# Product-key memory: exponents of a chunk from one pass of 120 rows, moving tiles spread by DMA

## The edit

The parts of the scores are laid out so that one pass of 120 rows (3 parts of 32 rows of one side, 3 parts of 8 rows of the other) gives the exponents of a chunk; 16 different moving tiles serve the 32 chunks. The turned parts are written to DRAM and read back into the 16 tiles by SyncE's queue, part of them copied 8 times. There are four turns an item instead of six, in chunks 16 to 22. GpSimd's split waits for the ranks of its item too. The order of the table's rows, which the host lays out, follows the new chunks.

```diff
-        pick_a, pick_b = s.sb("pick_a", [P, P], BF16), s.sb("pick_b", [P, 8, P], BF16)
+        pick_e = s.sb("pick_e", [120, 2, P], BF16)
...
-        src_a, src_d = s.sb("src_a", [TP, TILES, P], BF16), s.sb("src_d", [TP, TILES, 2, KEYS], BF16)
-        src_b = s.sb("src_b", [TP, TILES, 4, 112], BF16)
-        mov_a = [s.sb(f"mov_a{p}", [P, TK], BF16) for p in range(2)]
+        parts, src_d = s.sb("parts", [TP, TILES, 3, P], BF16), s.sb("src_d", [TP, TILES, 2, KEYS], BF16)
+        staged = s.sb("staged", [P, 3, TK], BF16)
         mov_d = [s.sb(f"mov_d{p}", [P, TK], BF16) for p in range(2)]
-        mov_b = [s.sb(f"mov_b{p}", [P, 4, TK], BF16) for p in range(2)]
+        mov_e = [s.sb(f"mov_e{p}", [120, 8, 2, TK], BF16) for p in range(2)]
+        firsts = nc.dram_tensor("me_firsts", (2, 3, 32, TK), BF16).ap()
+        seconds = nc.dram_tensor("me_seconds", (8, 3, 8, TK), BF16).ap()
...
+            def spread_scores(m, b):
+
+                sp.wait_ge(block_kept, 4 * m + 3)
+                for part in range(3):
+                    sp.dma_start(firsts[:, part], staged[0:KEYS, part, :]).then_inc(scattered, 16)
+                for part in range(3):
+                    sp.dma_start(seconds[:, part], staged[KEYS:P, part, :]).then_inc(scattered, 16)
+                sp.wait_ge(scattered, 96 * m + 96)
+                for half in range(2):
+                    sp.dma_start(mov_e[b % 2][0:96, :, half, :],
+                                 firsts[half].rearrange("a i t -> (a i) t").unsqueeze(1).to_broadcast([96, 8, TK])) \
+                        .then_inc(spread, 16)
+                    sp.dma_start(mov_e[b % 2][96:120, :, half, :], seconds.rearrange("g a x t -> (a x) g t")) \
+                        .then_inc(spread, 16)
...
+            def body(h, more=True):
+
+                for b in range(BLOCKS):
+                    if more and b == BLOCKS - 1:
+                        pieces(h + 1, (0, 1))
+                    if b < BLOCKS - 1 or more:
+                        spread_scores(BLOCKS * h + b + 1, b + 1)
+                    if more and b == BLOCKS - 1:
+                        pieces(h + 1, (2, 3))
+                if more:
+                    sp.wait_ge(q_made, BLOCKS * (h + 1))
+                    projections(h + 1)
+                    sp.wait_ge(out_made, 2 * BLOCKS * (h + 1))
+                    outputs(h + 1)
...
-                mine, quarters = sims[parity], [TP, TILES, 4, 16]
-                wide = [TP, TILES, KEYS]
+                mine = sims[parity]
+                part = [parts[:, :, i, :] for i in range(3)]
+                lo, hi = slice(0, KEYS), slice(KEYS, P)
                 pool.wait_ge(z_ready, m + 1)
-                reach(pool, block_made, 6 * m)
+                reach(pool, block_made, 4 * m)
+                pool.wait_ge(ranked, m + 1)
                 st.done(nc.gpsimd.tensor_tensor(shift[:], lowest[:], log_total[:], ALU.subtract))
-                st.then(nc.gpsimd.tensor_copy(src_a[:, :, 0:KEYS], mine[:, :, 0, :]))
-                st.done(nc.gpsimd.tensor_tensor(rest0[:], mine[:, :, 0, :], src_a[:, :, 0:KEYS], ALU.subtract))
-                st.then(nc.gpsimd.tensor_tensor(moved[:], mine[:, :, 1, :], bc(shift[:].unsqueeze(2), wide), ALU.add))
+                st.then(nc.gpsimd.tensor_copy(part[0][:, :, lo], mine[:, :, 0, :]))
+                st.done(nc.gpsimd.tensor_tensor(rest0[:], mine[:, :, 0, :], part[0][:, :, lo], ALU.subtract))
+                st.then(nc.gpsimd.tensor_tensor(moved[:], mine[:, :, 1, :],
+                                                bc(shift[:].unsqueeze(2), [TP, TILES, KEYS]), ALU.add))
                 pool.sem_inc(waited_p, 1)
-                st.done(nc.gpsimd.tensor_copy(src_a[:, :, KEYS:P], rest0[:]))
-                st.then(nc.gpsimd.tensor_copy(src_b[:, :, :, 64:80], moved[:].rearrange("p t (q i) -> p t q i", q=4)))
-                st.done(nc.gpsimd.tensor_tensor(src_b[:, :, :, 0:64], bc(rest0[:].unsqueeze(2), [TP, TILES, 4, KEYS]),
-                                                bc(src_a[:, :, KEYS:P].unsqueeze(2), [TP, TILES, 4, KEYS]),
-                                                ALU.subtract))
-                st.then(nc.gpsimd.tensor_tensor(rest1[:].rearrange("p t (q i) -> p t q i", q=4),
-                                                moved[:].rearrange("p t (q i) -> p t q i", q=4),
-                                                src_b[:, :, :, 64:80], ALU.subtract))
+                st.done(nc.gpsimd.tensor_copy(part[1][:, :, lo], rest0[:]))
+                st.then(nc.gpsimd.tensor_copy(part[0][:, :, hi], moved[:]))
+                st.done(nc.gpsimd.tensor_tensor(part[2][:, :, lo], rest0[:], part[1][:, :, lo], ALU.subtract))
+                st.then(nc.gpsimd.tensor_tensor(rest1[:], moved[:], part[0][:, :, hi], ALU.subtract))
                 pool.sem_inc(waited_p, 1)
-                st.then(nc.gpsimd.tensor_copy(src_b[:, :, :, 80:96], rest1[:].rearrange("p t (q i) -> p t q i", q=4)))
-                nc.gpsimd.tensor_tensor(src_b[:, :, :, 96:112], rest1[:].rearrange("p t (q i) -> p t q i", q=4),
-                                        src_b[:, :, :, 80:96], ALU.subtract).then_inc(split_ready, 1)
+                st.then(nc.gpsimd.tensor_copy(part[1][:, :, hi], rest1[:]))
+                nc.gpsimd.tensor_tensor(part[2][:, :, hi], rest1[:], part[1][:, :, hi], ALU.subtract) \
+                    .then_inc(split_ready, 1)
                 pool.wait_ge(split_ready, m + 1)
...
-                if c % 8 == 0:
-                    pe.wait_ge(block_kept, 6 * m + 2 + c // 8)
+                if c == 0:
+                    pe.wait_ge(spread, 64 * m + 64)
                 reach(pe, exped, k - 1)
-                nc.tensor.matmul(e_bank[:, c % 2, 0:TK], pick_a[:], mov_a[b % 2][:], start=True, stop=False)
-                nc.tensor.matmul(e_bank[:, c % 2, 0:TK], pick_b[0:112, c % 8, :], mov_b[b % 2][0:112, c // 8, :],
-                                 start=False, stop=True).then_inc(e_made, 1)
+                nc.tensor.matmul(e_bank[:, c % 2, 0:TK], pick_e[:, c % 2, :], mov_e[b % 2][:, c // 4, c // 2 % 2, :],
+                                 start=True, stop=True).then_inc(e_made, 1)
...
-                    if part == 0:
-                        rows, src = P, src_a[:, t, :]
-                    elif part == 5:
-                        rows, src = P, src_d[:, t].rearrange("p s k -> p (s k)")
-                    else:
-                        rows, src = 112, src_b[:, t, part - 1, :]
-                    ins = nc.tensor.matmul(dst[0:rows, TP * t:TP * t + TP], src, eye[:], start=True, stop=True)
+                    src = parts[:, t, part, :] if part < 3 else src_d[:, t].rearrange("p s k -> p (s k)")
+                    ins = nc.tensor.matmul(dst[:, TP * t:TP * t + TP], src, eye[:], start=True, stop=True)
                 ins.then_inc(block_made, 1)
...
-                if blocks and 16 <= c < 28 and c % 2 == 0:
+                if blocks and 16 <= c < 24 and c % 2 == 0:
...
             def keep_block(m, b, part, src):
+                act.wait_ge(block_made, 4 * m + part + 1)
                 if part == 0:
-                    rows, dst = P, mov_a[b % 2][:]
-                elif part == 5:
-                    rows, dst = P, mov_d[b % 2][:]
-                else:
-                    rows, dst = 112, mov_b[b % 2][0:112, part - 1, :]
-                act.wait_ge(block_made, 6 * m + part + 1)
-                nc.scalar.copy(dst, src[0:rows, 0:TK]).then_inc(block_kept, 1)
+                    reach(act, scattered, 96 * m)
+                dst = staged[:, part, :] if part < 3 else mov_d[b % 2][:]
+                nc.scalar.copy(dst, src[:, 0:TK]).then_inc(block_kept, 1)
...
-    out["memory"] = memory.reshape(8, 32, P, 2 * C).transpose(0, 2, 1, 3)
+    out["memory"] = memory.reshape(8, 8, 2, 4, 2, 32, 2 * C).transpose(0, 3, 5, 1, 4, 2, 6).reshape(8, P, 32, 2 * C)
```

More of the change, by code:

```diff
@@ L1412, in memory_attention @@
         wq_in, wo_in = s.sem("wq_in"), s.sem("wo_in")
+        scattered, spread = s.sem("scattered"), s.sem("spread")
         e_made, d_made, exped, masked, used = (s.sem(n) for n in ("e_made", "d_made", "exped", "masked", "used"))
@@ L1442, in outputs, with pieces @@
                 sp.dma_start(wo[:], A["L1_ffn_Wo"][bass.ds(h, 1)].rearrange("h d c -> (h d) c")).then_inc(wo_in, 16)
+            def spread_scores(m, b):
[11 more added lines that the diff above has]
+                        .then_inc(spread, 16)
+            def pieces(h, two):
+                for p in two:
+                    sp.wait_ge(used, CHUNKS * BLOCKS * h - CHUNKS + 8 * p + 8)
+                    table_piece(h, p)
+            def body(h, more=True):
[11 more added lines that the diff above has]
+                    outputs(h + 1)
             for p in range(4):
@@ L1447, in _ @@
             outputs(0)
[L1448 to L1455, removed]
+            spread_scores(0, 0)
+            with sp.Fori(0, HEADS - 1) as h:
+                body(h)
```

(42 more changed lines are left out.)

## The computation

```python
HEADS, NUM_KEYS, PK_TOPK, FINAL_TOPK = 8, 64, 16, 16
sim = jnp.einsum('pbnhd,pkhd->pbnhk', q, pk_keys)            # two sides of 64 scores
scores, idx = jax.lax.top_k(sim, PK_TOPK)
index = idx[0][..., :, None] + 64 * idx[1][..., None, :]      # flattened to 256
score = scores[0][..., :, None] + scores[1][..., None, :]     # flattened to 256
final_scores, pk_idx = jax.lax.top_k(score, FINAL_TOPK)
final_indices = jnp.take_along_axis(index, pk_idx, axis=-1)
kv_scores = jax.nn.softmax(final_scores, axis=-1)
...
k = jnp.einsum('bnhk,bnhkd->bnhd', kv_scores, keys_table[ind])    # 4096 rows a head
v = jnp.einsum('bnhk,bnhkd->bnhd', kv_scores, values_table[ind])
sim = jnp.where(causal, jnp.einsum('bihd,bjhd->bhij', q, k), neg)
out = jnp.einsum('bhij,bjhd->bhid', jax.nn.softmax(sim, axis=-1), v)
return out.transpose(0, 2, 1, 3).reshape(b, n, HEADS * DIM) @ Wo
```

## Where the time went without the edit

| what | before |
|---|---|
| median of 3 runs (lowest to highest) | 7114.36 us (7106.7 to 7115.19) |
| the profiled execution: its time, its span | 7114.61 us, 7112.8 us |
| mean granted clock of TensorE over the span | 0.827 |
| starts of L1520 (exponent pass), first and last | 2059.7 us, 5737.7 us |
| window 4000 to 4440 us: busy PE / DVE / ACT / POOL | 435.48 / 341.35 / 204.96 / 73.76 us, clock 0.99 |
| window 4900 to 5340 us: busy PE / DVE / ACT / POOL | 440.00 / 351.87 / 207.35 / 73.40 us, clock 1.00 |
| matmuls of a turn of src_b (L1559), 3500 to 3958 us | 124, busy 11.7 us |
| DMA over the span | 36.29 MB, mean 5 GB/s |

### One profiled run, no edit

The page is one execution under the profiler, slowest core; times in us unless marked ns, Lnnn a source line. Parts: engine busy times, 40 slices in busy tenths (PEclk is TensorE's granted clock), DMA queues, the critical chain, the costliest instruction groups (busy, mean ns, idle before and its releaser), DMA issues. The chain is left out here.

```text
span 7112.8 us, 111585 instructions
## 1 busy us (share of the span) xinstructions
PE 5569.4 (78%) x34553; PEld 3201.6 (45%) x34553; DVE 5162.5 (73%) x13435; ACT 2476.5 (35%) x5808; POOL 1419.0 (20%) x1111
## 2 busy tenths in 40 slices
PE   2433333344659999999999999999999978977868
PEld 1100013222534444444444444444444458866767
DVE  8798998655668777777777787877777745546653
ACT  3312110000224444444444444444444432323333
POOL 2242330477021111111112111111111100002000
PEclk6555555577769999999999999999999965568979
DMA  0000000000000000000000000000000000000000
GB/s 6 2 0 0 0 0 17 3 5 4 2 14 1 4 10 1 14 1 1 13 1 13 1 1 14 1 4 11 1 13 1 1 9 4 4 7 5 0 11 6
DMA packets 38646, 36.29 MB, mean 5 GB/s; under 512 B 29234, under 2 KB 32244, under 8 KB 37748
## 3 DMA queue, kind: packets, MB, share of 16 engines
q1 hardware_dynamic: 28916, 27.72, 1.4%
q0 software_dynamic: 9216, 2.08, 0.5%
HBM read 28.35 MB, written 1.43 MB: 4 GB/s over the span
## 5 line engine op out<-in xcount | busy, mean ns | idle before, releaser
L1538 PE MATMUL me_kv<-me_weight,me_table 128*128 128x484 f32 x4096 | 2081.8, 590 | 17.8 <-DVE me_weight L1818 10.2
L1818 DVE SCALAR_TENSOR_TENSOR me_weight<-me_d_bank,me_raw 128x484 f32<-128x484 f32 x2048 | 1348.7, 659 | 767.0 <-issue 377.5
L1715 ACT ACTIVATE me_raw<-me_e_bank 128x484 f32<-128x484 f32 x2048 | 1174.0, 573 | 1543.2 <-PE me_e_bank L1521 1529.1
L1538 PEld LDWEIGHTS me_kv<-me_weight,me_table 128*128 128x128 f32 x4096 | 694.3, 190 | 231.4 <-issue 88.7
L1520 PE MATMUL me_e_bank<-me_mov_a,me_pick_a 128*128 128x484 bf16 x2048 | 756.0, 369 | 14.1 <-ACT me_raw L1715 9.6
L1521 PE MATMUL me_e_bank<-me_mov_b,me_pick_b 112*128 112x484 bf16 x2048 | 759.8, 371 | 0.0
L1529 PE MATMUL me_d_bank<-me_mov_d,me_pick_d 128*128 128x484 bf16 x2048 | 755.6, 369 | 0.3 <-DVE me_weight L1818 0.3
L605 PE MATMUL ma_banks<-ma_bc_parts,ma_pick 96*128 96x484 bf16 x512 | 229.0, 603 | 489.9 <-DVE ma_state L764 414.6
L1488 POOL TENSOR_TENSOR me_shift<-me_lowest,me_log_total 121x4 f32<-121x4 f32 x64 | 13.7, 215 | 2956.2 <-ACT me_log_total L1740 2956.2
L1521 PEld LDWEIGHTS me_e_bank<-me_mov_b,me_pick_b 112*128 112x128 bf16 x2048 | 200.5, 98 | 634.0 <-issue 634.0
L1827 DVE TENSOR_TENSOR me_match<-me_code,me_step 121x2048 int16<-121x2048 int16 x256 | 419.0, 1637 | 0.1
(11 more groups left out here) (642 smaller groups left out, 9461.5 us busy)
## 6 DMA issues: line engine op xcount, KB each, us to landing
me_table<-in_memory SPq DMA_DIRECT2D x32, 512.0 KB, 3.8
gw_src_rows<-src_table,gw_src_at POOLq DMA_INDIRECT x144, 2.4
gw_dst_rows<-dst_table,gw_dst_at POOLq DMA_INDIRECT x144, 2.3
gt_dst_i<-in_L_ffn_edge_index SPq DMA_DIRECT2D x1, 1024.0 KB, 5.1
gt_src_i<-in_L_ffn_edge_index SPq DMA_DIRECT2D x1, 1024.0 KB, 7.4
re_plain<-in_L_ffn_W SPq DMA_DIRECT2D x2, 512.0 KB
pw_xT<-in_xT SPq DMA_DIRECT2D x1, 1000.0 KB, 4.6
out<-h SPq DMA_DIRECT2D x1, 968.0 KB
```

Of the source, the lines that this page charges most:

```text
L1538: ins = nc.tensor.matmul(kv[:, b % 2, 0:TK], table[:, c, :], weight[:, c % 4, :], start=(c == 0), stop=(c == CHUNKS - 1))
L1715: nc.scalar.activation(raw[:, c % 4, :], e_bank[:, c % 2, 0:TK], ACT.Exp).then_inc(exped, 1)
L1818: nc.vector.scalar_tensor_tensor(out=weight[:, c % 4, :], in0=d_bank[:, c % 2, 0:TK], scalar=15.5, in1=raw[:, c % 4, :], op0=ALU.is_le, op ...
```

## Measured

Slower: a run takes 3.1% more time than it did.

The changed kernel takes 7332.53 us (median of 4, 7332.12 to 7333.96) against 7114.77 us before (also a median of 4, one run more than in the table above): ratio 1.0309, 95% interval 1.0291 to 1.0327. It is 218 us slower. The profiled execution took 7333.96 us with a span of 7332.1 us.

A forecast was written before the change was run, and what follows sets the result against it. TensorE was taken to set the pace in the stage of 64 blocks. 64 x (4 + 1.4 - 1) = 280 us off, less some 10 us for the first transfer, gave 6844 us, range 6730 to 7030.

The forecast's parts named there:

- What bounds the stage, and TensorE's saving per item: In the stage of 64 blocks TensorE sets the pace; one pass and two turns fewer remove 7.3 us a block.
- How much of it would be gained: In chunks 0 to 27 VectorE is level or busier, so some 4 us a block are saved of TensorE's 7.3.
- The gain from GpSimd: Rank comparisons on VectorE: without GpSimd's work beside them, four may give back some 0.35 us each, 1.4 us a block.
- The trip through memory: Store, then 1920 packets loaded into the moving tiles: 6.6 us of packets plus fixed times, about 11.5 us a block.
- the first item's transfer: At the start of the stage, the first block's exposed transfer adds some 10 us.
- The time at hand: From keeping the third turned part (chunk 20 or 21) to chunk 29: 11 us, leaving about 1 us of wait.
- The clock: On TensorE, the clock falls behind stalls of 7 us a block; expected only in the 7170 us case, slower 0.10.
- its case for the other side: Loads into moving tiles: packets take twice as long or use few engines, 7 us stalls a block; 7170 us, slower 0.10.

## Looking back

### Why the prediction was wrong

The prediction was 6844 us, some 270 us less than before; the changed kernel takes 218 us more. The main cause: each of the 64 items stops about 8.6 us for its moving tiles, because the trip through memory takes 18.7 us (read in one item) and TensorE has only 10.3 us of other work. With the tiles filled once, and no trip, the kernel takes 6661.85 us; with the stores made for the first item alone and the loads for all it takes 6710.78 us; with the stores and half of the loads 6978.35 us; with the whole trip 7332.53 us.

The account of an item, in us: 57.5 before; 7.6 less for TensorE's work (49.9 with no trip); 8.6 more for the wait (419.1 us in 49 waits); 2.1 more that remain. That gives 60.6. The 2.1 are the chunks at the low clock behind the wait: with passes of no use put into the wait the clock stayed up, and an item took 59.0 us, which is 49.9, the 7.5 us of those passes and 1.7 us of wait, with nothing left over. The starts of the exponent pass span 201.9 us more than before (3879.9 against 3678.0 us), and the first of them comes 17.1 us later (2076.8 against 2059.7 us): 219 us, as much as the two profiled executions differ (7333.96 and 7114.61 us).

Point by point:

- **What bounds the stage, and TensorE's saving per item.** The prediction named TensorE, at 1.43 us a chunk without other work, and counted 7.3 us an item for one pass and two turns. Right: 7.6 us were measured with the trip taken out. (It gives the starts of the exponent pass before as spanning 3675.4 us; they span 3678.0, 57.5 us an item and not 57.4, which changes nothing.)
- **How much of it would be gained.** It cut these 7.3 us to 4, as VectorE would be level with TensorE in chunks 0 to 8, where it makes the ranks, and busier than it in chunks 9 to 27 (1.4 us a chunk against 1.23 for six bare passes). Wrong: with the tiles filled once the full saving is there, at 49.9 us an item. In chunks 0 to 8 VectorE was indeed nearly level, busy 17.06 of 17.71 us, but did not hold TensorE up. In chunks 9 to 27 it was busy 1.23 us a chunk (23.44 us over 19), and TensorE took 1.43 (27.17 us), as attention and turns come on top of its six passes.
- **The gain from GpSimd.** It expected 1.4 us an item from comparisons that no longer run beside GpSimd. The comparisons did fall, from 1.64 to 1.22 us. But in the kernel before, with GpSimd's split made to wait for the ranks and nothing else changed, the time stayed as it was (ratio 0.9995, 0.9986 to 1.0005). A faster VectorE was worth nothing there. With one pass less on TensorE it may have been worth something: four comparisons slower by 0.42 us would bring VectorE from 17.06 to about 18.7 us in chunks 0 to 8, over TensorE's 17.71 (an estimate from these numbers; no run has the one pass with the early split). The reading behind the gain was loose too. Both comparisons that it names ran beside the subtraction of 1024 elements (3508.84 to 3511.86 us): the one of 1.21 us started before it, the one of 2.53 us during it, and ended 1.1 us after it.
- **The trip through memory.** This is the step that turned the sign. The prediction put it at about 11.5 us; it takes 18.7. The terms: issuing six stores, 3.4 us, was left out; their landing after the last issue took 4.3 us and not 2.5; and the loads took 11.0 us from first issue to use and not 9.1, as their packets, put at 55 ns each and 6.6 us in all, last 75 ns and take 9.1 us from the first to the last (means over all items), with 1.9 us around them. The size of the packets does not explain the 75 ns: packets of 968 bytes in the stores last 59 ns, and the 546 packets of 1024 bytes in the kernel before 59 ns as well. With half of the loads it is 63 ns. Why a packet lasts longer in the long loads, which keep all 16 engines full, stays open. The wait came to 8.6 us and not 1. The first pass of the stage starts 17 us later, where the first item's transfer was put at 10.
- **The time at hand.** Eight chunks of about 1.4 us, 11 us, were predicted, 10.3 measured. The change itself shortens this time: each of its chunks became 0.2 us shorter (1.43 to 1.22 us), so what TensorE gained in these chunks came back as wait.
- **The clock.** The granted clock falls from 1.00 to 0.50 in the wait; filling the wait with passes of no use gave back 110 us. The prediction had this only in its case for the other side (stalls of 7 us, packets at twice the cost, 7170 us), to which it gave 0.10. The loads' packets cost 1.4 times the 55 ns, the stalls of 8.6 us were longer than 7, and the time went past that case.

The Trainium skill bears on two of these. *DMA: Bandwidth & Descriptors*, in "Anatomy of one DMA", gives a fit for transfers issued from GpSimd, about 2.0 us plus the bytes at 436 GB/s, and says that a write to HBM has the longest receipt. An estimate by that page is 2 x 2.0 us for the two hops plus 5.1 us for 0.37 MB of stores and 1.86 MB of loads, about 9.1 us. The trace has 18.7 us here, for transfers that SyncE issues and with loads at some 200 GB/s, and the measurement decides. *TensorE: Matmul & The Clock Gate*, in "What's actually happening", says that a monitor of the engine's activity halves its clock when it idles. The traces agree: 1.00 to 0.50 in the wait, and 0.99 over the stage with the wait filled.

### What to carry to other kernels

When an engine's pass is traded for a trip through memory, draw the trip as a chain with a date at each end: every issue, the landing of the stores, the issues and packets of the loads, against the work that is left for the waiting engine after it has become faster. A packet's cost has to come from a stretch in which as many move at once: 55 ns over a whole queue and 59 ns in short stores became 75 ns in loads that fill the engines. Each DMA instruction on one queue costs its issue, one after another, 0.3 to 0.6 us each here. A second engine that is busy 96% of a stretch (17.06 of 17.71 us) was still free of cost here: put its work beside all of the first engine's work, chunk by chunk, before you cap a gain with it.

### What the runs showed of the hardware that was not expected

- Issuing a store of 60.5 KB takes SyncE's queue 0.5 to 0.6 us (three in 1.57 and in 1.82 us), so that six small stores spend 3.4 us on issue alone; while they move, the DMA engines are a third busy (0.34 at 84 GB/s).
- Loads of 968-byte packets fill all DMA engines (shares of 0.99 to 1.15) and move only some 150 to 300 GB/s. A packet lasts 75 ns on average in 1920 of them, 63 ns in 960, and 59 ns in the 384 of the stores, all of 968 bytes.
- Adding 36 passes an item to TensorE, 7.5 us of work without use, made the kernel 110 us faster, as the granted clock stayed high (0.99 over 2500 to 5200 us, where it was 0.92).
- An int16 comparison on VectorE takes 1.22 us while GpSimd idles, and 1.64 us on average where GpSimd's split runs in the same stretch. Beside a subtraction of 1024 elements one that started first took 1.21 us, one that started second 2.53 us.
